# Ternary feed-forward unrolled, with its weights quantised inside the causal attention and their row scales carried in two f16 halves

### What is the reference?

```python
def activation_quant(x):
    scale = 127.0 / jnp.clip(jnp.max(jnp.abs(x), axis=-1, keepdims=True), 1e-05, None)
    y = jnp.clip(jnp.round(x * scale), -128, 127) / scale
    ...
def weight_quant(w):
    scale = jnp.clip(jnp.mean(jnp.abs(w), axis=-1, keepdims=True), 1e-05, None)
    quant = jnp.clip(jnp.round(w / scale), -1, 1) * scale
    ...
    return (w_q / scale, scale.T)
def bitlinear(x, w):
    x_q = activation_quant(x)
    w_q, scale = weight_quant(w)
    return jnp.einsum('bsd,hd->bsh', x_q, w_q) * scale
...
    h = bitlinear(x, w1)          # w1: 1024 x 256
    h = new_gelu(h)               # tanh form
    return bitlinear(h, w2)       # w2: 256 x 1024
...
x = x + tanh(g_xattn[3]) * causal_attention(_layernorm(x), ctx, ctx)
x = x + tanh(g_ffn[3]) * ternary_ffn(_layernorm(x), w1, w2)
```

### What was edited?

The ternary weights become an object that lives from the attention on. The attention's VectorE program quantises them in pieces after its tiles 1 to 9, and its DMA queue loads them at the start and turns them with DMA transposes. The row scale of each weight is multiplied into the ternary integers and stored as a high and a low f16 part, so that each product is accumulated over two parts. The ternary stage is rewritten as one unrolled run by quarters of four tiles: statistics and normalising by quarter, GELU read straight from PSUM with the token scale, the last rounding step on ScalarE, and the addition to `X` in one VectorE instruction.

```diff
+class TernaryWeights:
+        self.w1 = ctx.enter_context(nc.sbuf_tensor("tf_w1", [P, 2, KT, self.F], F16))
+        self.w2 = ctx.enter_context(nc.sbuf_tensor("tf_w2", [P, 2, self.NF, D], F16))
...
+    def load(self, sp):
+        sp.dma_start(self.f1[:, :, :], self.a["tf_w1"]).then_inc(self.s_f1, 16)
+        sp.dma_start(self.f2[:, :, :], self.a["tf_w2"]).then_inc(self.s_f2, 16)
+    def turn(self, sp):
+        sp.wait_ge(self.s_n1, 2 * self.NF)
+        for f in range(self.NF):
+            for part in range(2):
+                sp.dma_start_transpose(self.w1[:, part, :, f * P:(f + 1) * P], self.n1[:, part, f, :]).then_inc(self.s_w, 16)
+        sp.wait_ge(self.s_n2, 2 * KT)
+        for m in range(KT):
+            for part in range(2):
+                sp.dma_start_transpose(self.w2[:, part, :, m * P:(m + 1) * P], self.n2[:, part, m, :]).then_inc(self.s_w, 16)
+        sp.wait_ge(self.s_w, 16 * (2 * self.NF + 2 * KT))
+    def first_scales(self, dve):
+        chained(nc.vector.tensor_reduce(out=self.s1[:, :], in_=self.f1[:, :, :], axis=AXX, op=ALU.add, apply_absolute_value=True))
...
+    def first_halves(self, dve):
+        chained(nc.vector.tensor_copy(self.h16[:, :], self.s1[:, :]))
+        chained(nc.vector.tensor_copy(self.h1[:, :], self.h16[:, :]))
+        chained(nc.vector.tensor_tensor(self.l1[:, :], self.s1[:, :], self.h1[:, :], ALU.subtract))
+        for f in range(self.NF):
+            last = nc.vector.tensor_scalar(self.f1[:, f, :], self.f1[:, f, :], self.r1[:, f:f + 1], MAGIC, ALU.mult, ALU.add)
+        chained(last)
+    def first_rounded(self, dve):
+        self.chained(self.nc.vector.tensor_scalar(self.f1[:, :, :], self.f1[:, :, :], MAGIC, 1.0, ALU.subtract, ALU.min))
+    def first_scaled(self, dve, part):
+        for f in range(self.NF):
+            self.nc.vector.tensor_scalar(self.n1[:, part, f, :], self.f1[:, f, :], -1.0, (self.h1, self.l1)[part][:, f:f + 1],
+                                         ALU.max, ALU.mult).then_inc(self.s_n1, 1)
...
 def causal_attention(...):
                     sp.dma_start(cx[:, quarter(c), :], ...)
+                next_weights.load(sp)
+                next_weights.turn(sp)
...
                     evacuate(t)
+                    if t == 1:
+                        next_weights.first_scales(dve)
+                    if t == 2:
+                        next_weights.first_halves(dve)
+                    if t == 3:
+                        next_weights.first_rounded(dve)
+                    if t in (4, 5):
+                        next_weights.first_scaled(dve, t - 4)
+                    if t == 6:
+                        next_weights.second_scales(dve)
...
+                    if t == 9:
+                        next_weights.second_scaled(dve)
...
 def ternary_ffn(...):
+                def hidden(t):
+                    for half in range(2):
+                        for k in range(KT):
+                            for part in range(2):
+                                last = nc.tensor.matmul(Hp[:, t % 2, half * 512:(half + 1) * 512], sh.hT[:, 0, k, t * P:(t + 1) * P],
+                                                        w1[:, part, k, half * 512:(half + 1) * 512], ...)
+                def down(t):
+                    pe.wait_ge(s_gT, t + 1)
+                    if t:
+                        pe.wait_ge(s_res, t)
+                    for f in range(NF):
+                        for part in range(2):
+                            last = nc.tensor.matmul(O[:, :], gT[:, t % 2, f, :], w2[:, part, f, :], ...)
...
+                integers_turned(0)
+                hidden(0)
+                hidden(1)
+                integers_turned(1)
+                for t in range(NB):
+                    turned(t)
+                    if t + 2 < NB:
+                        hidden(t + 2)
+                    down(t)
+                    if t % Q == 1 and 1 < (t + 3) // Q < NQ:
+                        integers_turned((t + 3) // Q)
...
+                def gelu(t):
+                    act.wait_ge(s_H, t + 1)
+                    if t >= 2:
+                        act.wait_ge(s_z, t - 1)
+                    nc.scalar.activation(g[:, t % 2, :], Hp[:, t % 2, :], ACT.Gelu_apprx_tanh, scale=inv1[:, t:t + 1]).then_inc(s_g, 1)
+                def integers(t):
+                    act.wait_ge(s_z, t + 1)
+                    nc.scalar.activation(gi[:, t % 2, :], z[:, t % 2, :], ACT.Identity, bias=magic[:, 0:1]).then_inc(s_gi, 1)
+                def turned(t):
+                    act.wait_ge(s_T, t + 1)
+                    nc.scalar.activation(gT[:, t % 2, :, :], TP[:, t % 2, :, :], ACT.Copy).then_inc(s_gT, 1)
+                for c in range(NQ):
+                    deviations(c)
+                    if c < 2:
+                        for t in range(c * Q, (c + 1) * Q):
+                            normalise(t)
+                tokens(0)
+                normalise(8)
+                normalise(9)
+                gelu(0)
+                for t in range(NB):
+                    if t % Q == 2 and (t + 2) // Q < NQ:
+                        tokens((t + 2) // Q)
+                    if t + 1 < NB:
+                        gelu(t + 1)
+                    integers(t)
+                    if t + 10 < NB:
+                        normalise(t + 10)
+                    turned(t)
...
+                def integers(t):
+                    nc.vector.tensor_scalar(Z[:, t, :], sh.H[:, t, :], ra[:, t:t + 1], MAGIC, ALU.mult, ALU.add).then_inc(s_Z, 1)
+                    nc.vector.tensor_scalar(ints[:, t, :], Z[:, t, :], MAGIC, 127.0, ALU.subtract, ALU.min).then_inc(s_ints, 1)
+                def rounded(t):
...
+                    nc.vector.tensor_scalar(z[:, t % 2, :], g[:, t % 2, :], ra2[:, t:t + 1], MAGIC, ALU.mult, ALU.add).then_inc(s_z, 1)
+                def output(t):
+                    nc.vector.scalar_tensor_tensor(out=sh.X[:, t, :], in0=O[:, :], scalar=ga2[:, t:t + 1], in1=sh.X[:, t, :],
+                                                   op0=ALU.mult, op1=ALU.add).then_inc(s_res, 1)
+                for c in range(NQ):
+                    statistics(c)
+                    if c:
+                        scales(c - 1)
+                    if c == 2:
+                        steps(0)
+                        for t in range(Q):
+                            integers(t)
...
+                for t in range(NB):
+                    rounded(t)
+                    if t:
+                        output(t - 1)
+                    if t >= 2 and t + 6 < NB:
+                        if t % Q == 2:
+                            steps((t + 6) // Q)
+                        integers(t + 6)
+                output(NB - 1)
```

More of the change, by code:

```diff
@@ L2492, in _, with __init__, prepare, sb @@
                         outputs(ch)
-def causal_attention(nc, sh, a, gate):
+class TernaryWeights:
+    F, NF = 1024, 8
+    def __init__(self, nc, ctx, a):
+        self.nc, self.a = nc, a
+        self.w1 = ctx.enter_context(nc.sbuf_tensor("tf_w1", [P, 2, KT, self.F], F16))
+        self.w2 = ctx.enter_context(nc.sbuf_tensor("tf_w2", [P, 2, self.NF, D], F16))
+    def prepare(self, ctx):
+        nc, F, NF = self.nc, self.F, self.NF
+        def sb(n, shape, dt=F32):
+            return ctx.enter_context(nc.sbuf_tensor("tf_" + n, shape, dt))
+        def sem(n):
+            return nc.alloc_semaphore(name="tf_" + n)
+        self.f1 = sb("f1", [P, NF, D])
+        self.f2 = sb("f2", [P, KT, F])
+        self.n1 = sb("n1", [P, 2, NF, D], F16)
+        self.n2 = sb("n2", [P, 2, KT, F], F16)
+        self.s1, self.r1, self.h1, self.l1 = (sb(x, [P, NF]) for x in ("s1", "r1", "h1", "l1"))
+        self.h16 = sb("h16", [P, NF], F16)
+        self.s2, self.r2, self.h2, self.l2 = (sb(x, [P, KT]) for x in ("s2", "r2", "h2", "l2"))
+        self.g16 = sb("g16", [P, KT], F16)
+        self.s_f1, self.s_f2, self.s_c, self.s_n1, self.s_n2, self.s_w = map(sem, ("f1", "f2", "wchain", "n1", "n2", "turned"))
+    def load(self, sp):
[11 more added lines that the diff above has]
+        sp.wait_ge(self.s_w, 16 * (2 * self.NF + 2 * KT))
+    def start(self, dve):
+        self.chained = chain_on(dve, self.s_c)
+    def first_scales(self, dve):
+        nc, chained = self.nc, self.chained
+        dve.wait_ge(self.s_f1, 16)
+        chained(nc.vector.tensor_reduce(out=self.s1[:, :], in_=self.f1[:, :, :], axis=AXX, op=ALU.add, apply_absolute_value=True))
+        chained(nc.vector.tensor_scalar(self.s1[:, :], self.s1[:, :], 1.0 / D, 1e-5, ALU.mult, ALU.max))
+        chained(nc.vector.reciprocal(self.r1[:, :], self.s1[:, :]))
+    def first_halves(self, dve):
+        nc, chained = self.nc, self.chained
+        chained(nc.vector.tensor_copy(self.h16[:, :], self.s1[:, :]))
[10 more added lines that the diff above has]
+                                         ALU.max, ALU.mult).then_inc(self.s_n1, 1)
+    def second_scales(self, dve):
+        nc, chained = self.nc, self.chained
+        dve.wait_ge(self.s_f2, 16)
```

(190 more changed lines are left out.)

48 lines of the change are left out of this document (32 added, 16 removed).

### What did one profiled run look like?

One profiled execution on the slowest core, in us unless ns is written; L12 is line 12 of the kernel. 1 busy time (PEld: TensorE's weight loads), 2 busy tenths in 40 slices (PEclk: granted clock), 3 DMA queues, 4 the chain that ended last, 5 costly groups with the idle time before them and its releaser, 6 DMA issues. The chain is left out here.

```text
span 2603.7 us, 51864 instructions
## 1 busy us (share of the span) xinstructions
PE 2072.4 (80%) x17489; PEld 1142.7 (44%) x17513; DVE 1872.8 (72%) x3588; ACT 1497.9 (58%) x2764; POOL 872.7 (34%) x778
## 2 busy tenths in 40 slices
PE   4858999999977778999665888888888883468555
PEld 2335656565645546887342333233333332235323
DVE  5775655555565686334676999999999996757787
ACT  3445533333356654333426999999999992336332
POOL 5730000000025441003102777776777660144000
PEclk8779999999989979999775555555555556679866
DMA  6352222222240072222201445455444451010000
GB/s 193 85 217 65 68 66 67 65 68 64 68 146 2 22 267 50 70 66 72 73 2 30 93 90 94 90 93 91 91 93 91 93 90 42 1 33 2 33 8 24
DMA packets 377492, 193.98 MB, mean 75 GB/s; under 512 B 305563, under 2 KB 348827, under 8 KB 375195
## 3 DMA queue, kind: packets, MB, share of 16 engines
q1 hardware_dynamic: 374237, 183.16, 28.1%
q0 software_dynamic: 3072, 8.39, 1.0%
HBM read 95.25 MB, written 23.09 MB: 45 GB/s over the span
## 5 line engine op out<-in xcount | busy, mean ns | idle before, releaser
L2212 ACT ACTIVATE qa_e<-qa_S,qa_nb,qa_sq 128x512 uint8<-128x512 f32 (+1 forms) x805 | 708.9, 891 | 15.9 <-DVE qa_nb L2227 9.2
L2223 DVE TENSOR_REDUCE qa_mx<-qa_S 128x1 f32<-128x512 f32 x1024 | 636.8, 682 | 25.4 <-PE qa_S L2178 23.1
L2178 PE MATMUL qa_S<-qa_kT,qa_qb 128*128 128x512 f16 x1024 | 534.6, 610 | 115.4 <-ACT qa_e L2212 102.7
L2154 POOL CAST qa_pT<-qa_eT 128x2048 bf16<-128x2048 uint8 x256 | 483.4, 1891 | 210.2 <-DMA qa_eT<-qa_e 152.2
L2178 PEld LDWEIGHTS qa_S<-qa_kT,qa_qb 128*128 128x128 f16 x1024 | 89.4, 106 | 456.2 <-ACT qa_e L2212 440.8
L973 PE MATMUL moe_G<-hT,moe_W 128*128 (+1 forms) x792 | 193.8, 381 | 7.1 <-DVE moe_zero L941 7.1
L982 PE MATMUL moe_O<-moe_W,moe_ap 128*128 (+1 forms) x1584 | 194.5, 273 | 4.1 <-DVE moe_ap L937 4.1
L913 ACT ACTIVATE moe_ap<-moe_a 128x512 f16<-128x512 f32 x132 | 83.1, 629 | 195.1 <-DVE moe_a L935 195.1
L1116 POOL MEMSET rms_nothing<- 128x512 f16 x1 | 0.5, 524 | 579.9 <-POOLq L3047 579.9
L2187 PEld LDWEIGHTS qa_O<-qa_V,qa_pT 128*128 128x128 bf16 x4096 | 162.0, 107 | 74.6 <-issue 66.5
L973 PE MATMUL moe_U<-hT,moe_W 128*128 (+1 forms) x792 | 192.8, 379 | 0.0
(11 more groups left out here) (430 smaller groups left out, 3447.3 us busy)
## 6 DMA issues: line engine op xcount, KB each, us to landing
moe_wb<-weights_T SPq DMA_DIRECT2D x264, 128.0 KB, 2.8
moe_W<-in_moe_w SPq DMA_DIRECT2D x40, 384.0 KB, 11.7
moe_W<-in_moe_w SPq DMA_DIRECT2D x11, 1152.0 KB, 16.9
moe_xs_rows<-rms_nothing SPq DMA_DIRECT2D x46, 128.0 KB, 1.9
moe_ys_rows<-moe_ys SPq DMA_DIRECT2D x23, 256.0 KB, 2.1
conv_rows<-conv_parts SPq DMA_DIRECT2D x16, 256.0 KB, 3.5
qa_eT<-qa_e SPq DMA_TRANSPOSE x256, 3.0
conv_qst<-conv_rows SPq DMA_DIRECT2D x96, 32.0 KB
```

The source lines that it names most:

```text
L2154: nc.gpsimd.tensor_copy(pT[:, u % RING, :, :].rearrange("p (b r) q -> p b r q", r=2), pairs).then_inc(s_cast, 1)
L2178: nc.tensor.matmul(S[:, bank(m), :], qb[:, g // 2, j, g % 2, :], kT[:, g, q * QW:(q + 1) * QW], start=True, stop=True).then_inc(s_S, 1)
L2212: nc.scalar.activation(e8[:, u % RING, q * QW:(q + n) * QW], S[:, b:b + n, :].rearrange("p b c -> p (b c)"), ACT.Exp, bias=nb[:, u % 2:u % ...
L2223: nc.vector.reduce_max(mx[:, i, q:q + 1], S[:, bank(m + q), :], axis=AXX).then_inc(s_mx, 1)
```

### What were the times without the change?

| | before |
|---|---|
| median of three runs | 2625.26 us |
| profiled execution, its time | 2605.44 us |
| profiled execution, its span | 2603.7 us |
| TensorE (PE) busy over the span | 2072.4 us, 80% |
| VectorE (DVE) busy | 1872.8 us, 72% |
| ScalarE (ACT) busy | 1497.9 us, 58% |
| mean granted TensorE clock | 0.763 |
| TensorE transposes of the GELU integers (tf_TP, L2955), all 16 tiles, busy | 14.7 us |

### Faster or slower?

The kernel now needs 1.6% less time.

| | before | after |
|---|---|---|
| median | 2628.2 us (4 runs, 2621.84 to 2631.79) | 2584.52 us (4 runs, 2580.40 to 2594.16) |
| profiled execution, its time and span | 2605.44 us, 2603.7 us | 2580.4 us, 2578.7 us |
| start of the attention | 2296.64 us | 2308.69 us |
| attention, to VectorE's first instruction of the ternary stage | 146.9 us | 161.4 us |
| opening, to the first GELU maximum | 52.4 us | 18.3 us |

The ratio of after to before is 0.9842, with a 95% interval of 0.9805 to 0.9878: faster by some 41 us, between 32 and 51 (the two medians lie 43.7 us apart). The two traces differ by 37 us in the stages that the change touches (+14.5 -34.1 -16.9 -0.5). The attention started 12 us later in the profiled execution of after, in stages with no change; most of it lies between the last expert products and the quantised attention. So the stages have to be compared, not the two spans.

What follows compares the result with a forecast made beforehand. It took VectorE (21.52 of 25 us busy) to bound the old loop. Opening -32, loop -22 and attention +8 gave -46 us, or -44 with a little given back: 2581 us, range 2564 to 2605.

Steps and rivals of the forecast that it cites:

- The opening: Ternary stage's start: first GELU tile about 20 us after it instead of 52, saving 32 us.
- The loop's new period: Ternary loop: 5.2 us per tile at a mostly high clock, against 6.7 before.
- what bounds the steady tile: Ternary loop: chain of hidden product, GELU, integers, transposes, with ScalarE passes of about 1.02 us, about 4.8 us.
- VectorE's work, put at 4.2 us a tile: Ternary loop: VectorE's work per tile after dropping several passes and taking on the token integers, about 4.2 us.
- The saving: Ternary loop: 15 periods at 5.2 instead of 6.7 us per tile save 22 us.
- the attention's charge: Attention: some 21 us of added VectorE work, where VectorE idles 6.7 of 25 us, charged at 8 us.
- Its mechanism: Attention: VectorE pieces above about 1 us delay the next maxima, on which TensorE waits.
- the drain: End of the ternary stage: stays about equal, near 12 us.
- the 2 us held back for a wait at the attention's end: End of attention: a little given back for a wait there, turning the sum of -46 us into -44.
- the weight transposes land in time: Attention: the weight transposes should land before attention ends.
- The clock that was feared to stay low: Ternary loop: TensorE held about 8.1 us per tile, loop 21 us longer, attention paying 25, 2639 us; slower overall 0.03.
- the forecast's own sum at the old clock: Ternary loop, TensorE: doubled products 6.5 us per tile plus 0.9 us of transposes, 7.4 us at the old clock.

### Why was the prediction right in its time and where its terms missed?

The forecast was 2581 us, 44 us less than before; the measured median is 2584.52 us, and the ratio of 0.9842 makes it 41 us less. The main cause is the rewritten ternary stage: in the traces its opening is 34.1 us shorter and its loop 16.9 us, and the attention gives 14.5 us back. Of the opening, 19.8 us come from moving the weights, for which the attention pays 14.25; the other 14.3 of the opening and the loop's 16.9 come from the stage's own new form. That the total came so close is in part luck: the misses below go both ways, and the unchanged stages alone moved by 12 us between the two profiled executions.

The opening was right. It was forecast that the first GELU tile would come about 20 us after the stage's start instead of 52, a saving of 32 us; it came after 18.3 us and saved 34.1. What the forecast did not say is how little of it the moved weights are worth. With the weights quantised at the head of the ternary stage, the opening was 38.2 us and the attention 147.1 us: 19.8 us came from the move, and the attention paid 14.25 for it. The other 14.3 us of the opening, what is left for layernorm and integers by quarters, were paid for nowhere.

The loop's new period was right: forecast 5.2 us a tile, measured 78.6 / 15 = 5.24, with a steady cycle of 4.59 us where 4.8 was forecast. So was what bounds the steady tile: rounding on ScalarE, transposes, hidden product, GELU; VectorE's work, put at 4.2 us a tile, came to 3.2 (48.49 us over 15 periods) and stood beside it. The average hides two misses that offset each other: the steady tile was 0.2 us shorter than forecast, and the slow tiles cost 9.7 us over the loop, where the forecast left them 0.4 us a tile, 6 us in all. The saving was too high, 22 us forecast against 16.9, because the old loop was taken as 15 periods of 6.7 us, 100.5 us; from its first to its last maximum it took 95.5 us. Its pairs came 13.1 us apart on average and not 13.40, and in the last pair the second tile followed 3.8 us behind the first, not 6.7. Nor did VectorE alone bound the old loop: in a pair of 13.29 us it waited only 1.04, but that wait was the end of a chain of two transposes, copies and output products, 8.06 us long.

The step that failed is the attention's charge: 8 us for about 21 us of VectorE work, measured 14.5 us for 23.8 us. Its mechanism, that long pieces delay the maxima on which TensorE waits, held; the size did not. Two things were off. The pieces ran slower there than alone: eight scaling passes over 256 elements took 3.46 us in the attention and 2.19 us in the ternary stage, where GpSimd does nothing. And whole pieces of up to 4 us were placed after one tile. A piece of 1.21 us left a tile at the 7.26 us that it takes without one; 3.69 us in one tile made it 10.28. Of VectorE's 6.7 idle us in 25, only what lies beside each tile can be used by that tile. The same work, with the second weight's sums ahead of the tile loop and the rest cut to about 2 us a tile, made the attention 148.6 us and the whole kernel 2567.09 us. This miss and the loop's took 11.6 us off the forecast gain (6.5 and 5.1); the opening (2.1), the drain (0.5) and the 2 us held back for a wait at the attention's end, which did not come, put 4.6 back: 37 us in the traces. That the weight transposes land in time was right: the last were issued by 2434 us, and the attention ended at 2469.

The clock that was feared to stay low did not: it was 0.95 in the loop. (The fear was priced at 8.1 us of TensorE a tile; the forecast's own sum at the old clock gives 7.4.) A high clock alone does not make the gain. With one VectorE pass put back between hidden product and GELU, behind the rounding, the loop took 98.0 us, more than the 95.5 us before, though the clock over it was 0.91 against 0.65. With half the product columns the clock was 0.88, and the loop was 12.5 us shorter still. But with doubled products the gain needs the clock: a tile whose hidden product ran at the lower clock level took 3.38 us for it in place of 1.74. As an estimate from these two rows, 15 such tiles would add 24.6 us, more than the 16.9 that the loop gained. So the gain of the loop needs both, a cycle without VectorE's passes, which a run showed, and the high clock, which is estimated.

Four things stay open. What lifted the clock from 0.65 was not singled out; it is not the doubled columns alone, as half of them left it at 0.88. No run separates the VectorE passes that left the loop from its new order, which took the output product and ScalarE's copy out of the cycle as well; one pass put back undoes the gain, and that does not say what each of the two gave. The traces account for 37 us and the timed runs for 41, with 32 to 51 as the interval; the unchanged stages alone moved by 12 us between the two profiled executions, so the difference cannot be told from that. And no run took the layernorm by quarters away alone; its 14.3 us are the opening's saving less the moved weights, which took VectorE much the same time in the old opening (19.6 us) as in the run with the weights at the head of the stage (19.8).

### What carries over to other kernels?

Ask of each pass whether it lies in the cycle that repeats, and where it stands in its engine's order: a 1.3 us pass of an engine that was busy for 13.5 of 25 us cost this loop 19.4 us, and 34.8 us when it was put ahead of two others. That an engine idles for a share of a stage does not make work moved there free; here it was free only up to the idle time beside each tile (1.21 us cost nothing, 1.7 us up to 0.5, 3.69 us 3.0), so cut it to that size. And take the old loop's length from its first to its last tile, not from a pair's period times the tiles.

### What did the runs show of the hardware?

VectorE's `tensor_scalar` passes and GpSimd's work slowed each other here. The eight passes over 256 elements took 3.46 us beside GpSimd and 2.19 us alone; single ones took between 0.34 and 0.85 us beside it and 0.35 alone. GpSimd's casts of the attention took 0.40 us each before and with the weights at the head of the ternary stage, and 0.50 and 0.45 us on average beside the pieces. The sum over 2,048 elements (`tensor_reduce`) took 2.27 us beside GpSimd and 2.29 us alone. The Trainium skill, "SBUF — State Buffer", section "Who interferes with whom", says that `tensor_scalar` can use the port pair that it shares with GpSimd, and that then the later of the two waits until the other has finished, while `tensor_reduce` never does. The numbers here agree with both.

TensorE's clock moved within the loop. In the steady period the hidden product's 4,096 columns took 1.74 us, at a granted clock of 1.00, the 2.4 GHz level; in the tile after the turning of the next four tiles' integers they took more. From the chain of waits and the timeline of after:

```profile
2546.96 0.67 PE tf_TP L3016 x8
2547.63 3.38 PE tf_H L3006 x8
```

```profile
2524.18 1.04 PE L3016 MATMUL tf_TP<-identh,tf_gi 128*128 128x128 f16 x8 [3.15 <-ACT tf_gi L3066]
```

At 2547.63 us the same columns took 3.38 us, at a granted clock of 0.53, the 1.2 GHz level: 1.64 us more for one tile's hidden product. In the other such tile the eight transposes took 1.04 us in place of 0.62, at a granted clock of 0.50. Ahead of both tiles TensorE had waited 3.15 us for ScalarE. The Trainium skill, "TensorE: Matmul & The Clock Gate", part 1, calls half rate the default that activity lifts. The trace agrees: the low level came behind a wait of TensorE, and in the next tile the transposes took 0.62 us again.
